# Storing the output of an attention and expert layer from two queues, half the rows on each

## The chip, the cores and the metric

The kernel runs on all 8 cores of one Trainium2 chip. Every core runs the same program on its own 128 query rows and talks to no other core. The metric is the device time in microseconds (us) of the slowest core, as the median of a few runs.

## What is computed

One layer of a transformer for x of 4 x 256 rows with 128 features: cross-attention with 16 heads of 8 features against a context, then a feed-forward part with 32 routed experts (the best 8 per row count) and one shared expert, both added to their input:

```python
x = x + attention(layernorm(x), ctx_1024, ctx_1024, mask, w_q, w_k, w_v, w_o, b_o)
x = x + ffn(layernorm(x), gate_w, gate_bias, expert_gate, expert_up, expert_down,
            shared_gate, shared_up, shared_down)
return x
# ffn: weights of the top 8 of 32 experts (sigmoid scores, best 2 of 4 groups), times 2.5;
#      sum over experts of weight * (silu(x @ wg.T) * (x @ wu.T)) @ wd.T, plus the shared expert
```

Each core returns 128 rows of 128 float32 numbers, 64 KB.

## The kernel before

The program is written engine by engine: each engine has its own list of instructions (`@block.sync` is SP, SyncE; `@block.scalar` is ACT, ScalarE; `@block.vector` is DVE, VectorE; `@block.tensor` is PE, TensorE; `@block.gpsimd` is POOL), and semaphores are all that orders one list against another. Nothing is scheduled by a planner.

In the order of time: SP queues all loads but one (lines 211 to 218), and ACT queues `k_in` (line 455), the only transfer on ACT's queue. Then come the projections, the scores, the exponentials (line 466) and the products with the values (line 314), in eight units of two heads. The feed-forward part works with the 2176 hidden features on the partitions, in six groups (`FFN_GROUPS`): gate products (line 403) and up products (line 411) on TensorE, the function silu on ACT (line 518), the products of gate, up and expert weight on VectorE (lines 619 and 627), and the down product (line 429), 17 pairs of tiles that TensorE sums up in `o_ps`, 34 matrix instructions in the trace.

The end is a single file. When the last down product is done, VectorE adds `x1` and writes `y_sb`, 128 partitions by 128 numbers (line 677), and raises the semaphore `y_ready`. SP has waited for that since its last load was queued. It then starts one transfer of the whole tile to `out` (line 220), which raises the semaphore `stored` by 16 when it has landed, and SP waits for 16 (line 221). Behind that every engine leaves its list: it drains what it has in work and meets the others at a barrier, and then the program ends. In the trace this leaving has line 65, which isn't a line of the kernel. ACT's last work is the last silu at line 518; behind it nothing stands on ACT but the leaving.

Of the kernel before, what the change touches and what calls it, by code (L numbers as in the profile page):

```python
# [21 lines left out]
P = 128  # L22
# [41 lines left out]
def build(nc, x, kpack, qpack, vpack, rows, mask, wgT, wuT, wdT, out):  # L64
    with ExitStack() as ctx:
        def sb(name, shape, dt=F32):
            return ctx.enter_context(nc.sbuf_tensor(name, shape, dt))
# [4 lines left out]
        def sem(name):  # L72
            return ctx.enter_context(nc.semaphore(name))
# [54 lines left out]
        y_sb = sb("y_sb", [P, D])  # L128
# [33 lines left out]
        g_ready, u_ready, gate_ready = sem("g_ready"), sem("u_ready"), sem("gate_ready")  # L162
        up_copied, gu_ready, pool_gu_ready = sem("up_copied"), sem("gu_ready"), sem("pool_gu_ready")
        hid_ready, wb_ps = sem("hid_ready"), sem("wb_ps")
        down_done, y_ready, stored = sem("down_done"), sem("y_ready"), sem("stored")

        def copied(u):

# [12 lines left out]
        def g_place(k):  # L181
            return t_ps[:, k % GATE_RING, 0:FFN_GROUPS[k][1] * P]

        def u_place(k):
            if k == 0:
                return o_ps[:, 2 * P:3 * P]
            first, count = FFN_GROUPS[k]
            return s_ps[:, first // 4, first % 4 * P:(first % 4 + count) * P]

        def t_bank(u):  # L190
            return t_ps[:, u % T_RING, :]
# [5 lines left out]
        def s_place(u, i):  # L197

            return s_bank(u)[:, i * S:(i + 1) * S]

        def t_place(u, i):

            if u == UNITS - 1 and i == 0:
                return s_bank(UNITS - BATCH + 1)[:, 0:KC * P].rearrange("k (c q) -> k c q", c=KC)
            return t_bank(u).rearrange("k (c i q) -> k c i q", c=KC, i=UH)[:, :, i, :]
# [3 lines left out]
        @block.sync  # L209
        def _(sp):  # L210
            sp.dma_start(x_sb[:, :], x).then_inc(d_x, 16)
            sp.dma_start(q_in[:, :], qpack).then_inc(d_q, 16)
            sp.dma_start(mask_sb[:, :], mask).then_inc(d_mask, 16)
            sp.dma_start(v_in[:, :], vpack).then_inc(d_v, 16)
            sp.dma_start(row_sb[:, :], rows.partition_broadcast(P)).then_inc(d_rows, 16)
            sp.dma_start(wg_sb[:, :], wgT).then_inc(d_wg, 16)
            sp.dma_start(wu_sb[:, :], wuT).then_inc(d_wu, 16)
            sp.dma_start(wd_sb[:, :, :], wdT).then_inc(d_wd, 16)
            sp.wait_ge(y_ready, 1)
            sp.dma_start(out, y_sb[:, :]).then_inc(stored, 16)  # L220
            sp.wait_ge(stored, 16)

        @block.gpsimd
        def _(pool):
# [228 lines left out]
        @block.scalar  # L453
        def _(act):
            act.dma_start(k_in[:, :], kpack).then_inc(d_k, 16)

            nc.scalar.activation(tiny[:, :], ones[:, 0:1], ACT.Exp)

            act.wait_ge(k_ps, 1)
            nc.scalar.activation(kT[:, :], k_place, ACT.Copy).then_inc(kT_ready, 1)  # L460

            def exponentials(u):
                act.wait_ge(top_ready, u + 1)
                for i in range(UH):
                    h = UH * u + i
                    nc.scalar.activation(prob[:, u, i, :], s_place(u, i),  # L466
                                         ACT.Exp, bias=minus_top[:, h:h + 1],
                                         accum_out=z[:, h:h + 1]).then_inc(p_ready, 1)

            def turned_copy(u):  # L470
                act.wait_ge(turned, u + 1)
                if u == UNITS - 1:
                    nc.scalar.activation(probT[:, u, :, P:2 * P], t_place(u, 1), ACT.Copy).then_inc(pT_act, 1)
                    return
                nc.scalar.activation(probT[:, u, :, :].rearrange("k c q -> k (c q)"), t_bank(u),
                                     ACT.Copy).then_inc(pT_act, 1)

            def place_values():

                act.wait_ge(v_ps, 1)  # L480
                act.wait_ge(pool_set, 1)
                for c in range(KC):
                    placed = v_wide[:, c, :].rearrange("p (s w) -> p s w", s=NGRP)[:, :, 0:P].rearrange(
                        "p s (r w) -> p s r w", r=GH)[:, :, :, 0:DK]
                    nc.scalar.activation(placed, v_place[:, c * P:(c + 1) * P].rearrange("p (s r d) -> p s r d", s=NGRP, d=DK),
                                         ACT.Copy).then_inc(v_ready, 1)

            exponentials(0)
            exponentials(1)
            exponentials(2)  # L490
            exponentials(3)
            turned_copy(1)
            place_values()
            exponentials(4)
            exponentials(5)
            exponentials(6)
            exponentials(7)
            turned_copy(6)
            turned_copy(7)
            act.wait_ge(zT_ps, 1)  # L500
            nc.scalar.activation(zT[:, :], m_ps[:, 0:P], ACT.Copy).then_inc(zT_ready, 1)

            act.wait_ge(x1cT_ps, 1)
            nc.scalar.activation(x1cT[:, :], x1cT_place, ACT.Copy).then_inc(x1cT_ready, 1)

            act.wait_ge(stats2_ready, 1)
            nc.scalar.activation(x1[:, :], m_ps[:, 0:D], ACT.Copy).then_inc(x1_ready, 1)

            act.wait_ge(logit_ready, 1)
            act.wait_ge(minus_rstd2_ready, 1)  # L510
            nc.scalar.activation(eneg[:, :], logit_place, ACT.Exp, scale=minus_rstd2[:, :]).then_inc(eneg_ready, 1)
            nc.scalar.activation(tiny[:, :], ones[:, 0:1], ACT.Silu)

            act.wait_ge(u_ready, UP_ORDER.index(POOL_GROUP) + 1)
            nc.scalar.activation(up_sb[:, :], u_place(POOL_GROUP), ACT.Copy).then_inc(up_copied, 1)
            for k, (_, count) in enumerate(FFN_GROUPS):
                act.wait_ge(g_ready, k + 1)
                nc.scalar.activation(gate[:, k, 0:count * P], g_place(k), ACT.Silu).then_inc(gate_ready, 1)  # L518

        @block.vector  # L520
        def _(dve):
# [207 lines left out]
```

## Time and profile before

| | us |
|---|---|
| median of 3 runs | 41.14 (41.08 to 41.18) |
| the profiled execution, device time | 40.95 |
| its span on the slowest core, core 5 | 39.2 |
| spans of the 8 cores | 38.0 to 39.2 |

The profiled execution took 40.95 us, and the slowest core's first to last instruction fill 39.2 us of it, so 1.75 us lie around the span. It was 0.19 us below the median of the runs. All times inside the trace count from the start of the span of core 5.

In the trace "SPq" and "ACTq" are the sequencers of SP and ACT: a row with DMA_DIRECT2D is the time in which the sequencer starts a transfer, not the transfer itself. "To landing" counts from the start of that row to the last increment of the transfer's semaphore.

### The profile page before, as it was taken

What the parts mean: (1) busy time and instruction counts of PE and PEld (TensorE: products, weight loads), DVE (VectorE), ACT (ScalarE), POOL (GpSimd) and SP (SyncE); (2) the same over time, 40 slices, a digit from 0 to 9 for tenths busy, and PEclk for the clock granted to TensorE, in tenths of its full rate; (3) what the DMA queues carried; (4) which work ended last, traced back from release to release, by engine and by line L of the source; (5) the groups of instructions that cost most, each with busy time, mean ns of one, the idle gap of its engine ahead of it and who ended that gap; (6) DMA issues with size and microseconds to landing.
All of it is one profiled execution on the core that took longest, in us unless ns stands there. A gap on an engine that the chain in (4) does not pass through costs nothing.

```text
span 39.2 us, 748 instructions; the slowest of 8 cores (38.0 to 39.2 us)
## 1 busy us (share of the span) xinstructions
PE 33.1 (85%) x273; PEld 23.6 (60%) x273; DVE 21.5 (55%) x67; ACT 17.0 (43%) x53; POOL 6.5 (16%) x15
## 2 busy tenths in 40 slices
PE   2999999699929979829999996999999979999600
PEld 1333233445605346528767784999999959999400
DVE  0004240270499902999989026258886789797200
ACT  0860003000069999499875504196625664100000
POOL 4800500904000060000004100500000009400000
PEclk9999999999999999999999999999999999999999
DMA  0169779999999899610000000000100000000010
GB/s 0 16 235 262 41 132 219 230 338 338 364 347 347 302 356 347 267 44 0 17 0 0 0 0 0 0 0 0 25 0 0 0 0 0 0 8 0 0 41 26
DMA packets 1444, 4.21 MB, mean 108 GB/s; under 512 B 160, under 2 KB 1056, under 8 KB 1056
## 3 DMA queue, kind: packets, MB, share of 16 engines
q1 hardware_dynamic: 1296, 3.97, 34.6%
q10 hardware_dynamic: 144, 0.20, 1.4%
q8 instruction: 2, 0.03, 0.4%
q14 instruction: 2, 0.02, 0.1%
HBM read 4.10 MB, written 0.07 MB: 106 GB/s over the span
## 4 chain that ended last, share of the span: by engine, by line
PE 74%; ACT 9%; DVE 8%; issue 1%
PE s_ps L325 13%; PE o_ps L429 10%; PE s_ps L411 9%; PE t_ps L403 9%; PE o_ps L314 7%; ACT prob L466 7%; PE t_ps L286 6%; PE s_ps L272 5%; DVE minus_top L549 5%; PE s_ps L259 4%; PE t_ps L330 3%; DVE probT L555 2%; ACT gate L518 2%; PE t_ps L336 1%; PE s_ps L379 1%
## 5 line engine op out<-in xcount | busy, mean ns | idle before, releaser
L466 ACT ACTIVATE prob<-s_ps,minus_top 128x256 f32<-128x256 f32 x16 | 7.3, 480 | 5.4 <-DVE minus_top L549 5.3
L549 DVE TENSOR_REDUCE minus_top<-s_ps 128x2 f32<-128x512 f32 x8 | 5.1, 684 | 3.3 <-PE s_ps L272 3.3
L286 PE MATMUL t_ps<-q_in,prob 128*128 128x128 f32 x30 | 5.2, 288 | 1.7 <-DVE probT L555 0.9
L325 PE MATMUL s_ps<-const-bfloat16-1.0 128*32 128x512 bf16 x13 | 5.0, 553 | 0.8 <-PEq L721 0.8
L286 PEld LDWEIGHTS t_ps<-q_in,prob 128*128 128x128 f32 x30 | 3.1, 141 | 3.7 <-ACT prob L466 1.6
L403 PE MATMUL t_ps<-x2T,wg_sb 128*128 128x128 f32 x34 | 4.5, 278 | 0.2 <-ACT gate L518 0.2
L403 PEld LDWEIGHTS t_ps<-x2T,wg_sb 128*128 128x128 f32 x34 | 4.1, 192 | 0.4 <-ACT gate L518 0.4
L429 PE MATMUL o_ps<-wd_sb,hid 128*128 128x128 f32 x34 | 4.0, 275 | 0.0
L411 PE MATMUL s_ps<-x1cT,wu_sb 128*128 128x128 f32 x32 | 3.9, 278 | 0.0
L429 PEld LDWEIGHTS o_ps<-wd_sb,hid 128*128 128x128 f32 x34 | 3.9, 192 | 0.0
L518 ACT ACTIVATE gate<-t_ps 128x512 f32<-128x512 f32 (+2 forms) x6 | 2.7, 472 | 2.6 <-PE t_ps L403 2.6
L411 PEld LDWEIGHTS s_ps<-x1cT,wu_sb 128*128 128x128 f32 x32 | 3.7, 192 | 0.0
L325 PEld LDWEIGHTS s_ps<-const-bfloat16-1.0 128*32 128x32 bf16 x13 | 1.5, 127 | 3.6 <-issue 3.3
L555 DVE COPY probT<-t_ps 128x512 f32<-128x512 f32 x5 | 3.4, 682 | 0.1
L466 ACT ACTIVATION_READ_ACCUMULATOR prob<-s_ps,minus_top 128x1 f32 x16 | 3.4, 212 | 0.0
L619 DVE TENSOR_TENSOR hid<-gw_sb,s_ps 128x512 f32<-128x512 f32 (+1 forms) x5 | 2.8, 579 | 0.4 <-POOL gw_sb L254 0.3
L314 PE MATMUL o_ps<-probT,v_wide 128*32 128x128 f32 x64 | 3.0, 278 | 0.0
L259 PE MATMUL s_ps<-bias,identb 128*128 128x512 bf16 x8 | 2.4, 379 | 0.3 <-ACT prob L466 0.3
L627 DVE TENSOR_TENSOR gw_sb<-s_ps,gate 128x512 f32<-128x512 f32 (+1 forms) x4 | 2.2, 554 | 0.6 <-ACT gate L518 0.6
L254 POOL TENSOR_TENSOR gw_sb<-gate,up_sb 128x512 f32<-128x512 f32 x1 | 1.3, 1276 | 7.4 <-ACT gate L518 7.4
L314 PEld LDWEIGHTS o_ps<-probT,v_wide 128*32 128x32 f32 x64 | 2.1, 109 | 0.6 <-issue 0.3
L272 PE MATMUL s_ps<-kT,q_placed 32*128 32x256 f32 x32 | 2.3, 400 | 0.0
(98 smaller groups left out, 34.8 us busy)
## 6 DMA issues: line engine op xcount, KB each, us to landing
wg_sb<-in_wgT SPq DMA_DIRECT2D x1, 1088.0 KB, 8.6
wu_sb<-in_wuT SPq DMA_DIRECT2D x1, 1088.0 KB, 11.5
wd_sb<-in_wdT SPq DMA_DIRECT2D x1, 1088.0 KB, 14.0
k_in<-in_kpack ACTq DMA_DIRECT2D x1, 192.0 KB, 2.9
v_in<-in_vpack SPq DMA_DIRECT2D x1, 144.0 KB, 5.1
q_in<-in_qpack SPq DMA_DIRECT2D x1, 130.0 KB, 2.8
mask_sb<-in_mask SPq DMA_DIRECT2D x1, 128.0 KB, 5.1
row_sb<-in_rows SPq DMA_DIRECT2D x1, 80.0 KB, 6.3
```

Of the source, the lines that this page charges most:

```text
L259: nc.tensor.matmul(place, identb[:, :], bias[:, :].unsqueeze(1).broadcast_to([P, heads, S]), start=True, stop=False, skip_group_check=True)
L272: last = nc.tensor.matmul(s_place(BATCH * b + j, i), q_placed[rows_of, UH * b + i, :], kT[rows_of, :], start=False, stop=True, skip_group_ ...
L286: last = nc.tensor.transpose(t_place(u, i)[:, c, :], prob[:, u, i, c * P:(c + 1) * P], ident)
L314: last = nc.tensor.matmul(o_ps[ROWS * r:ROWS * (r + 1), 0:P], v_wide[:, c, slot * P + ROWS * r:slot * P + ROWS * (r + 1)], probT[:, u, c, ...
L325: nc.tensor.matmul(bank[0:ROWS, :], ones[:, 0:ROWS], ones, start=True, stop=True, skip_group_check=True)
L403: last = nc.tensor.matmul(g_place(k)[:, i * P:(i + 1) * P], wg_sb[:, (first + i) * P:(first + i + 1) * P], x2T[:, :], start=True, stop=True)
L411: last = nc.tensor.matmul(u_place(k)[:, i * P:(i + 1) * P], wu_sb[:, (first + i) * P:(first + i + 1) * P], (x1cT if k else x2T)[:, :], sta ...
L429: last = nc.tensor.matmul(o_ps[:, 0:D], hid[:, k, i * P:(i + 1) * P], wd_sb[:, first + i, :], start=(k == 0), stop=(k == NFG - 1 and i == ...
L466: nc.scalar.activation(prob[:, u, i, :], s_place(u, i), ACT.Exp, bias=minus_top[:, h:h + 1], accum_out=z[:, h:h + 1]).then_inc(p_ready, 1)
L518: nc.scalar.activation(gate[:, k, 0:count * P], g_place(k), ACT.Silu).then_inc(gate_ready, 1)
L549: nc.vector.tensor_reduce(minus_top[:, UH * u:UH * (u + 1)], s_bank(u).rearrange("q (i k) -> q i k", k=S), AX.X, ALU.max, negate=True).the ...
L555: nc.vector.tensor_copy(probT[:, u, :, :].rearrange("k c q -> k (c q)"), t_bank(u)).then_inc(pT_dve, 1)
```

## The change

The output tile is stored by two transfers of 64 partitions each. SP's transfer takes the rows 0 to 63, and ACT's transfer, at the end of ACT's list, takes the rows 64 to 127. Both wait for `y_ready`. Each raises a semaphore of its own by 16 (`stored` and `stored_by_act`), and SP waits for both. ACT itself doesn't wait for its transfer.

```diff
-        down_done, y_ready, stored = sem("down_done"), sem("y_ready"), sem("stored")
+        down_done, y_ready = sem("down_done"), sem("y_ready")
+        stored, stored_by_act = sem("stored"), sem("stored_by_act")
...
             sp.wait_ge(y_ready, 1)
-            sp.dma_start(out, y_sb[:, :]).then_inc(stored, 16)
+            sp.dma_start(out[0:P // 2, :], y_sb[0:P // 2, :]).then_inc(stored, 16)
             sp.wait_ge(stored, 16)
+            sp.wait_ge(stored_by_act, 16)
...
                 nc.scalar.activation(gate[:, k, 0:count * P], g_place(k), ACT.Silu).then_inc(gate_ready, 1)
+            act.wait_ge(y_ready, 1)
+            act.dma_start(out[P // 2:P, :], y_sb[P // 2:P, :]).then_inc(stored_by_act, 16)
```

On ACT, the end of its list before, from the load of the table for silu on (the branch with line 65 is the leaving):

```order
L512 ACT_TABLE_LOAD
L512 ACTIVATE tiny<-const-bfloat16-1.0 128x1
L515 ACTIVATE up_sb<-s_ps 128x512 [waits u_ready]
L518 ACTIVATE gate<-t_ps 128x128 [waits g_ready]
L518 ACTIVATE gate<-t_ps 128x512 [waits g_ready] x3
L518 ACTIVATE gate<-t_ps 128x256 [waits g_ready] x2
L65 UNCONDITIONAL_BRANCH
```

And the same place now, where the line numbers are higher by two:

```order
L514 ACT_TABLE_LOAD
L514 ACTIVATE tiny<-const-bfloat16-1.0 128x1
L517 ACTIVATE up_sb<-s_ps 128x512 [waits u_ready]
L520 ACTIVATE gate<-t_ps 128x128 [waits g_ready]
L520 ACTIVATE gate<-t_ps 128x512 [waits g_ready] x3
L520 ACTIVATE gate<-t_ps 128x256 [waits g_ready] x2
L522 DMA out<-y_sb 64x128 [waits y_ready]
L65 UNCONDITIONAL_BRANCH
```

One transfer came in between the last silu and the leaving; nothing else on ACT moved. On SP, the end of its list before, from the first of the three weight loads on:

```order
L216 DMA wg_sb<-in_wgT 128x2176
L217 DMA wu_sb<-in_wuT 128x2176
L218 DMA wd_sb<-in_wdT 128x2176
L220 DMA out<-y_sb 128x128 [waits y_ready]
L65 UNCONDITIONAL_BRANCH [waits stored]
```

And now:

```order
L217 DMA wg_sb<-in_wgT 128x2176
L218 DMA wu_sb<-in_wuT 128x2176
L219 DMA wd_sb<-in_wdT 128x2176
L221 DMA out<-y_sb 64x128 [waits y_ready]
L65 UNCONDITIONAL_BRANCH [waits stored_by_act,stored]
```

The transfer at the end of SP's list moves 64 rows where it moved 128, and the leaving waits for two semaphores. The lists of TensorE, VectorE and GpSimd are the same.

## Rows read from the trace of the kernel before

**Rows 1.** Page, the span in 40 slices: busy tenths of TensorE and of the DMA engines.

```profile
PE   2999999699929979829999996999999979999600
...
DMA  0169779999999899610000000000100000000010
```

**Rows 2.** Chain that ended last, from 33 us on: start us, us, what.

```profile
33.03 3.81 PE o_ps L429 x34
...
36.86 0.29 DVE y_sb L677
```

**Rows 3.** Timeline of SP's sequencer: start us, us, engine line op out<-in.

```profile
37.18 0.35 SPq L220 DMA_DIRECT2D out<-y_sb  x1
```

**Rows 4.** Waits of SP's sequencer: waited for, us in total, times, longest.

```profile
SPq L65 <- DMA out<-y_sb: 1.3, 1, 1.3
```

**Rows 5.** DMA issues: out<-in queue op xcount, KB each, us from issue to landing.

```profile
k_in<-in_kpack ACTq DMA_DIRECT2D x1, 192.0 KB, 2.9
...
x_sb<-in_x SPq DMA_DIRECT2D x1, 64.0 KB, 2.7
out<-y_sb SPq DMA_DIRECT2D x1, 64.0 KB, 1.6
```

**Rows 6.** Stretches: length, PE, PEld, DVE, ACT, POOL busy, clock, DMA share, GB/s.

```profile
37.18:37.53 0.35, 0.00 (x0) 0.00 (x0) 0.00 (x0) 0.00 (x0) 0.00 (x0) 1.00 0.00 0
37.53:37.95 0.42, 0.00 (x0) 0.00 (x0) 0.00 (x0) 0.00 (x0) 0.00 (x0) 1.00 0.00 0
37.95:38.45 0.50, 0.00 (x0) 0.00 (x0) 0.00 (x0) 0.00 (x0) 0.00 (x0) 1.00 0.45 131
38.45:38.78 0.33, 0.00 (x0) 0.00 (x0) 0.00 (x0) 0.00 (x0) 0.00 (x0) 1.00 0.00 0
38.78:39.20 0.42, 0.00 (x0) 0.00 (x0) 0.00 (x0) 0.00 (x0) 0.00 (x0) 1.00 0.00 0
```

**Rows 7.** DMA queues of the page (q1 is SP's, q10 ACT's): packets, MB, share.

```profile
q1 hardware_dynamic: 1296, 3.97, 34.6%
q10 hardware_dynamic: 144, 0.20, 1.4%
```

**Rows 8.** Timeline of ACT, its last row; columns as in rows 3.

```profile
33.07 0.38 ACT L518 ACTIVATE gate<-t_ps 128x256 f32<-128x256 f32 x1 [0.52 <-PE t_ps L403]
```

**Rows 9.** Leaving, line 65: ns min/median/max, first and last start us.

```profile
L65 POOLq EVENT_SEMAPHORE  x2: 17/17/17, 39.0 to 39.1; - x2
...
L65 ACTq DRAIN  x1: 414/414/414, 33.1 to 33.1; - x1
```

**Rows 10.** Issues of three transfers by their lines, columns as in rows 9.

```profile
L455 ACTq DMA_DIRECT2D k_in<-in_kpack x1: 396/396/396, 0.7 to 0.7; - x1
...
L211 SPq DMA_DIRECT2D x_sb<-in_x x1: 377/377/377, 0.7 to 0.7; - x1
...
L220 SPq DMA_DIRECT2D out<-y_sb x1: 348/348/348, 37.2 to 37.2; - x1
```

**Rows 11.** Stretches of 0.05 us while the output moves, columns as in rows 6.

```profile
38.10:38.15 0.05, 0.00 (x0) 0.00 (x0) 0.00 (x0) 0.00 (x0) 0.00 (x0) 1.00 0.87 266
...
38.20:38.25 0.05, 0.00 (x0) 0.00 (x0) 0.00 (x0) 0.00 (x0) 0.00 (x0) 1.00 0.86 246
38.25:38.30 0.05, 0.00 (x0) 0.00 (x0) 0.00 (x0) 0.00 (x0) 0.00 (x0) 1.00 0.39 103
```

**Rows 12.** DMA issues of core 0 and of core 4, columns as in rows 5.

```profile
out<-y_sb SPq DMA_DIRECT2D x1, 64.0 KB, 1.5
...
out<-y_sb SPq DMA_DIRECT2D x1, 64.0 KB, 1.7
```

**Rows 13.** Stretches after the first transfers were started, columns as in rows 6.

```profile
0.70:1.70 1.00, 0.94 (x3) 0.42 (x4) 0.00 (x0) 0.55 (x1) 0.98 (x3) 1.00 0.00 0
1.70:2.30 0.60, 0.60 (x3) 0.17 (x2) 0.00 (x0) 0.60 (x1) 0.13 (x3) 1.00 0.32 47
2.30:3.30 1.00, 1.00 (x4) 0.33 (x3) 0.00 (x0) 0.33 (x2) 0.00 (x0) 1.00 0.98 341
```

## The prediction

> **What bounds the kernel now.** I read the page's slices first, to see which part of the kernel the change can touch at all. TensorE is busy nearly everywhere up to 37 us, and in the last two slices, 1.96 us, it does nothing; in one of them the DMA engines move something [rows 1]. The change touches nothing ahead of that, so the question is what the last 2 us are made of. The chain of waits gives what stands in front: the down products fill 33.03 to 36.84 us, and the sum of line 677 then takes 0.29 us and ends at 37.15 [rows 2]. From there on all is the store and the leaving. SP starts the transfer at 37.18, 0.03 us after VectorE's end, and that takes its sequencer 0.35 us [rows 3]. It then waits 1.3 us for the landing [rows 4], which comes 1.6 us after the start of the issue [rows 5].
>
> The windows cut this tail of 2.02 us into five pieces [rows 6]: 0.35 us of issuing, 0.42 us in which nothing moves yet, 0.50 us in which the 64 KB move, 0.33 us between the last packet and the semaphore's last increment, and 0.42 us of leaving. Only the third depends on bytes for certain. In it the 16 DMA engines are busy 0.45 of 0.50 us, so 0.45 x 0.50 = 0.225 us each. A transfer makes 9 packets per engine: nine transfers on SP's queue made 1296 packets, ACT's one made 144, so each is 144 whatever its size, and 144 / 16 = 9 [rows 7]. With 128 rows that is 8 packets of data and one more per engine; one packet takes 0.225 / 9 = 0.025 us.
>
> **The change part by part.** First ACT's list. ACT's last silu ends at 33.07 + 0.38 = 33.45 us [rows 8], and the new wait begins there, 3.7 us before `y_ready` comes. Behind it on ACT stands only the leaving, and nobody waits for ACT there before SP is through: ACT would be free at about 37.18 + 0.40 = 37.6 us, and SP gets its landing at 37.18 + 1.6 = 38.8 [rows 3, 5]. The drain of 0.41 us that ACT has at 33.1 [rows 9] lies in the same cover. Cost on the path: nothing, unless ACT's part of the transfer is late by itself. If the cover were gone the price would be that drain, 0.41 us.
>
> The issue. The halves are issued at the same time by two sequencers. What an issue of 64 rows takes is not in the trace. From above: issues of two queues in the same moment are there once, at the start, with 396 ns on ACT and 377 ns on SP, where SP's lone issue of the output takes 348 [rows 10]; the later of the two would then end 396 - 348 = 48 ns later than now. From below: in the pair at the start, ACT's took 19 ns more than SP's for three times the bytes and the same number of packets [rows 5, 10], so bytes hardly count, but the number of rows was always 128, and half the rows might take half of it, 0.17 us less. I take +0.05, since the pair at the start is the only row in which both queues issue at once.
>
> The movement. Bytes and engines are the same. Each engine now gets 4 data packets and one more from each queue, 10 where it had 9. At 0.025 us a packet that is +0.025 us. The other bound: while the transfer runs, the engines are 0.87 busy in the middle and 0.39 from 38.25 us on [rows 11], and the stretch is longer than the mean busy time, 0.50 against 0.225, because some start and some end late [rows 6]. If two queues fill all engines evenly from the start, up to 0.50 - 0.225 - 0.025 = 0.25 us could go. I take a fifth of that, -0.05, since at a share of 0.87 the engines are the limit in the middle, and only the edges are open.
>
> The Trainium skill speaks against the change here: "DMA: Bandwidth & Descriptors", section Rules for kernel authors, says that copies of two disjoint halves of the partitions aren't worth making, since either half spreads over all 16 DMA engines and they share these. The share of 0.87 in the middle bears it out; by that rule alone the -0.05 is gone, and the sum below would be 0.095 instead of 0.045 us.
>
> The landing. 0.33 us from the last packet to the semaphore, for one queue. It stays for each half; SP needs the later of the two. Over the eight cores this store's landing takes from 1.5 to 1.7 us [rows 12], but that is between cores; on one core the later of two should be off by a small part. I take 0, with +0.05 as the upper bound and 0 as the lower, since a maximum of two can't come earlier than either.
>
> SP's second wait. The leaving waits for two semaphores. One semaphore instruction takes 17 ns [rows 9]. I take +0.02; it is 0 if ACT's half lands first and the wait is on the same instruction.
>
> The sum: 0.05 (issue) + 0.025 (packets) - 0.05 (edges) + 0 (later of two) + 0.02 (second wait) = +0.045 us. On the profiled execution's own 40.95 us that makes 40.995; its span of 39.2 becomes about 39.25. The median of the runs is 0.19 us higher, and 41.14 + 0.045 = 41.18 us. In words: no change that can be measured. A measurement of this kernel can tell about 0.2% from no change, 0.08 us.
>
> **The rivals.**
>
> Second half generated behind the first (slower). If whatever turns an issue into packets serves one queue at a time, ACT's half only begins when SP's is done. For it: behind the double issue at the start nothing moves until 1.70 us, 1.0 us after the issue, and until 2.30 only 47 GB/s [rows 13], where the lone output had its first packets 0.77 us after its issue [rows 6]; and all landings there took 2.7 us and more [rows 5]. Against it: both issues took under 0.4 us, and neither shows a wait for the other [rows 10]; and those are loads, eight cores starting cold. The price is at least 1.0 - 0.77 = 0.23 us, and at most a whole issue, 0.35 us. The second half's own movement is shorter by at most half the busy time, 0.225 / 2 = 0.11 us, so 0.12 to 0.35 us remain, 41.26 to 41.49; likeliest 41.35. It decides as soon as the delay of the second half is larger than those 0.11 us.
>
> The Trainium skill states such a rule: "Perfetto Trace Analysis", section DMA Instruction — HWDGE (DVE, Sync), draws a unit that makes the descriptors, shared by the issuing sequencers and locked by one at a time, with the time of waiting for the lock inside the reported issue. By that one of the two issues at the start should have come out long, and 396 beside 377 ns don't show it.
>
> Smaller halves finish sooner (faster). If the time ahead of the first packet (0.42 us) or the issue grows with rows, or the late starters vanish, the gain is up to 0.17 on the issue and up to 0.25 on the movement, though not both in full. For it: the stretch of moving is twice as long as the busy time in it [rows 6]. Against it: the issue didn't care about bytes, and the middle of the transfer is full [rows 11]. With all of the edges gone the sum is 0.05 + 0.025 + 0.02 - 0.25 = -0.155 us, 40.98; with the issue's half as well it is -0.17 + 0.025 + 0.02 - 0.25 = -0.375 us, 40.77. I give it 40.98.
>
> The change doesn't do what it says: if ACT's issue came late because ACT was still busy, the halves would run one behind the other. ACT is idle from 33.45 us [rows 8], so I give this nothing.
>
> **How the numbers follow.** No measurable change, between 41.06 and 41.22: 0.46, predicted at 41.18. Second half delayed, or the small terms (issue 0.05, packets 0.025, wait 0.02, later of two 0.05) all falling on the dear side, 0.145 in sum without the gain: 0.35, of which the delay itself 0.18. Faster by the edges or the issue: 0.19. The range of 8 in 10 runs from 41.00, which leaves out the far end of the faster case, to 41.40, which takes in the lower half of the delay. The predicted time is that of the first case.
>
> **What the profile of the changed kernel would show.** ACT's row of line 522 should start within 0.05 us of SP's of line 221, both between 0.34 and 0.40 us long; if one is 0.5 or more, the second rival's lock is real. The page should show 1296 - 144 + 80 = 1232 packets on SP's queue and 144 + 80 = 224 on ACT's, 16 more in all. The first packets should come 0.75 to 0.85 us after the issue and the stretch of moving should be 0.4 to 0.5 us long; under 0.35 speaks for the faster case, two humps for the slower one. Both landings should be 1.6 to 1.7 us; the wait of SP's leaving should be about 1.3 us, and from the landing to the end about 0.42 to 0.44. The prediction is wrong if a landing is under 1.5 or over 1.8 us, or if anything ahead of 37.15 us moved.

## The result and the profile after

| | before | changed |
|---|---|---|
| median of the runs made together | 41.11 us | 41.64 us |
| the profiled execution | 40.95 us | 41.64 us |
| its span on the slowest core | 39.2 us (core 5) | 39.9 us (core 4) |
| from the end of the sum in `y_sb` to the end of the span, mean of 8 cores | 1.99 us | 2.54 us |

The ratio is 1.0139 (95% interval 1.0098 to 1.0179): the changed kernel is slower by 0.53 us. The prediction, 41.18 us in a range of 41.0 to 41.4, is wrong. In some executions, whatever the kernel, two or more cores show a clock of about 0.95 and the time is some per cent longer; the ratios leave out the executions that this lengthened.

The last line of the table is the number to follow. I call it the tail. It grew by 0.55 us (1.95 to 2.10 us on the eight cores before, 2.50 to 2.59 after), as much as the loss. Tails, and the first and last packets named below, are taken from the start and end times of the trace, which are in ns; the spans as printed are rounded to 0.1 us.

What stands ahead of the tail is the same work. The chain of waits of the changed kernel, core 4 (answers to [rows 2]; line numbers are higher by two, and by four on VectorE; columns: start us, us, what):

```profile
33.17 3.81 PE o_ps L431 x34
36.98 0.02 issue
37.00 0.29 DVE y_sb L681
```

The down products take 3.81 us and the sum 0.29 as before. The sum ends at 37.29 us here and at 37.15 in [rows 2]. Over the eight cores it ended between 35.99 and 37.15 us before (mean 36.82), and between 36.36 and 37.29 now (mean 36.98). Kernels further down that differ from the changed one only behind the sum have means from 36.43 to 36.97, so a shift of this size is scatter.

The queues on the page of the changed kernel (answers to [rows 7]):

```profile
q1 hardware_dynamic: 1232, 3.93, 32.9%
q10 hardware_dynamic: 224, 0.23, 1.7%
```

1232 and 224 packets are what the split should make: 80 packets for each half. Now the issues, from the timelines of SP's and of ACT's sequencer (answer to [rows 3]):

```profile
37.32 0.53 SPq L221 DMA_DIRECT2D out<-y_sb  x1
```

```profile
37.32 0.55 ACTq L522 DMA_DIRECT2D out<-y_sb  x1
```

Both start at once, so ACT isn't late. But each issue takes 0.53 to 0.55 us, where the whole tile took 0.35. On the other seven cores it is the same (0.53 and 0.55 to 0.56). The landings, from the DMA issues (answer to [rows 5]), and the waits of SP's sequencer (answer to [rows 4]):

```profile
out<-y_sb SPq DMA_DIRECT2D x1, 32.0 KB, 1.8
out<-y_sb ACTq DMA_DIRECT2D x1, 32.0 KB, 2.1
```

```profile
SPq L223 <- DMA out<-y_sb: 1.6, 1, 1.6
```

SP's half lands 1.8 us after its start and ACT's after 2.1; over the eight cores it is 1.8 to 1.9 and 2.0 to 2.1, against 1.5 to 1.7 for the whole. The last row also shows that a wait has an instruction of its own now, with line 223; before, the leaving with line 65 held the only one. The stretches of the tail (answers to [rows 6]; length, five engines busy, clock, DMA share, GB/s):

```profile
37.32:37.87 0.55, 0.00 (x0) 0.00 (x0) 0.00 (x0) 0.00 (x0) 0.00 (x0) 1.00 0.00 0
37.87:38.45 0.58, 0.00 (x0) 0.00 (x0) 0.00 (x0) 0.00 (x0) 0.00 (x0) 1.00 0.00 0
38.45:38.75 0.30, 0.00 (x0) 0.00 (x0) 0.00 (x0) 0.00 (x0) 0.00 (x0) 1.00 0.45 108
38.75:39.10 0.35, 0.00 (x0) 0.00 (x0) 0.00 (x0) 0.00 (x0) 0.00 (x0) 1.00 0.40 95
```

and a finer cut (answers to [rows 11]):

```profile
38.60:38.65 0.05, 0.00 (x0) 0.00 (x0) 0.00 (x0) 0.00 (x0) 0.00 (x0) 1.00 0.73 174
38.65:38.70 0.05, 0.00 (x0) 0.00 (x0) 0.00 (x0) 0.00 (x0) 0.00 (x0) 1.00 0.55 123
38.70:38.75 0.05, 0.00 (x0) 0.00 (x0) 0.00 (x0) 0.00 (x0) 0.00 (x0) 1.00 0.22 52
38.75:38.80 0.05, 0.00 (x0) 0.00 (x0) 0.00 (x0) 0.00 (x0) 0.00 (x0) 1.00 0.38 92
38.80:38.85 0.05, 0.00 (x0) 0.00 (x0) 0.00 (x0) 0.00 (x0) 0.00 (x0) 1.00 0.67 164
```

In this second fence the engines dip to a share of 0.22 between two humps. The edges of such windows are coarse, and the even cores differ from the odd ones, so a core is best compared with itself. Core 4 before, from its own issue at 36.87 us on, and core 4 of the changed kernel with closer edges:

```profile
37.22:37.71 0.49, 0.00 (x0) 0.00 (x0) 0.00 (x0) 0.00 (x0) 0.00 (x0) 1.00 0.00 0
37.71:38.07 0.36, 0.00 (x0) 0.00 (x0) 0.00 (x0) 0.00 (x0) 0.00 (x0) 1.00 0.63 182
```

```profile
38.48:39.06 0.58, 0.00 (x0) 0.00 (x0) 0.00 (x0) 0.00 (x0) 0.00 (x0) 1.00 0.47 113
```

From the start and end of each packet in the trace, by queue:

| us | even cores | odd cores |
|---|---|---|
| before: first packet after the start of SP's issue | 0.84 to 0.85 | 0.80 |
| before: first to last packet | 0.35 to 0.36 | 0.43 to 0.44 |
| changed: first packet after the start of SP's issue | 1.17 to 1.18 | 1.12 |
| changed: ACT's first packet behind SP's first | 0.26 to 0.27 | 0.16 to 0.17 |
| changed: first to last packet of SP's half, and of ACT's | 0.30 to 0.31 | 0.39 |
| changed: first to last packet of both together | 0.57 | 0.56 |

Three things are to be seen. The first packet comes 0.32 to 0.33 us later than before on the same core, nearly twice the 0.18 us that the issue itself grew by. Then ACT's packets begin 0.16 to 0.27 us behind SP's, though the two issues started within 0.01 us of each other; on the even cores SP's are nearly through by then (the two humps), on the odd ones the two halves overlap. And from the last packet to the end of the span it is 0.80 us on average, where it was 0.75.

### The profile page after: what moved, and what is told of

It is laid out like the page before. It is cut to its first block, busy times and chain, and to the rows that moved or that the text cites. A ratio compares the mean times of both kernels' runs of the same rounds, so it can differ in the third digit from the quotient of the medians.

```text
span 39.9 us, 750 instructions; the slowest of 8 cores (38.9 to 39.9 us)
## 1 busy us (share of the span) xinstructions
PE 33.3 (83%) x273; PEld 23.7 (59%) x273; DVE 21.5 (54%) x67; ACT 17.0 (43%) x53; POOL 6.5 (16%) x15
## 3 DMA queue, kind: packets, MB, share of 16 engines
q1 hardware_dynamic: 1232, 3.93, 32.9%
## 4 chain that ended last, share of the span: by engine, by line
PE 73%; ACT 9%; DVE 8%; issue 1%
PE s_ps L327 13%; PE o_ps L431 10%; PE s_ps L413 9%; PE t_ps L405 9%; PE o_ps L316 7%; ACT prob L468 7%; PE t_ps L288 6%; PE s_ps L274 5%; DVE minus_top L553 5%; PE s_ps L261 4%; PE t_ps L332 3%; DVE probT L559 2%; ACT gate L520 2%; PE t_ps L338 1%; PE s_ps L381 1%
```

## The experiments

Three suspicions came out of that. The two issues disturb each other because they start in the same moment (called theory 1 below), a transfer of 64 rows is dear by itself (theory 2), or ACT's queue is slow (theory 3). For each kernel I give the mean tail of the eight cores. It is read from one profiled execution, in which the tails of one kernel lie within 0.2 us of each other, so that it tells terms of 0.1 us apart where a single time doesn't.

**One half alone.** Rows 0 to 63 by SP, nothing by ACT.

```diff
-            sp.wait_ge(stored_by_act, 16)
...
-            act.wait_ge(y_ready, 1)
-            act.dma_start(out[P // 2:P, :], y_sb[P // 2:P, :]).then_inc(stored_by_act, 16)
```

> SP stores rows 0 to 63 alone; the rows 64 to 127 of each core are not stored, and ACT issues nothing at the end. Theory 1 (two issues in the same moment get in each other's way): alone, the issue takes 0.35 us or less and the landing comes 1.5 to 1.6 us after its start, so that the tail from the end of the sum into y_sb is 1.9 to 2.0 us. Theory 2 (a transfer of 64 rows is dear by itself, 0.53 us of issue): the issue takes 0.53 us and the landing 1.8 us. Theory 3 (only ACT's queue is late): as theory 1 for SP.

Its core 6, stretches from the issue on:

```profile
37.36:37.89 0.53, 0.00 (x0) 0.00 (x0) 0.00 (x0) 0.00 (x0) 0.00 (x0) 1.00 0.00 0
37.89:38.50 0.61, 0.00 (x0) 0.00 (x0) 0.00 (x0) 0.00 (x0) 0.00 (x0) 1.00 0.00 0
38.50:38.82 0.32, 0.00 (x0) 0.00 (x0) 0.00 (x0) 0.00 (x0) 0.00 (x0) 1.00 0.42 103
```

and with closer edges, beside core 6 of the kernel before:

```profile
38.53:38.84 0.31, 0.00 (x0) 0.00 (x0) 0.00 (x0) 0.00 (x0) 0.00 (x0) 1.00 0.44 106
```

```profile
37.72:38.08 0.36, 0.00 (x0) 0.00 (x0) 0.00 (x0) 0.00 (x0) 0.00 (x0) 1.00 0.63 182
```

With nobody beside it the issue still takes 0.53 us and the landing 1.8, and the first packet comes at the same 1.17 or 1.12 us after the start as in the changed kernel. The tail is 2.24 us on average, 0.25 more than with the whole tile, for half of the bytes. Core by core, 0.32 us are lost ahead of the first packet, and the movement gives back only 0.05 (0.30 us instead of 0.35 on the even cores, 0.39 instead of 0.43 on the odd ones). Theory 2 has this part; theory 1 had expected 0.35 us of issue.

**The whole tile by ACT.**

```diff
-            sp.wait_ge(y_ready, 1)
-            sp.dma_start(out[0:P // 2, :], y_sb[0:P // 2, :]).then_inc(stored, 16)
-            sp.wait_ge(stored, 16)
...
-            act.dma_start(out[P // 2:P, :], y_sb[P // 2:P, :]).then_inc(stored_by_act, 16)
+            act.dma_start(out, y_sb[:, :]).then_inc(stored_by_act, 16)
```

> The whole tile in one transfer, from ACT's queue instead of SP's; SP only waits for the landing. Theory 1 (two issues in the same moment): ACT's issue takes 0.35 to 0.40 us and lands 1.6 to 1.65 us after its start, the time is that of before within 0.1 us. Theory 3 (ACT's queue is late by itself): landing after 1.9 to 2.1 us and 0.3 to 0.5 us more in all. Theory 2 (64 rows are dear): as theory 1.

```profile
37.45 0.35 ACTq L519 DMA_DIRECT2D out<-y_sb  x1
```

0.35 us of issue, landings of 1.6 to 1.7 us, a tail of 2.04 and 41.19 us beside 41.12 of the kernel before, one execution each. ACT's queue is as good as SP's; the third suspicion falls.

**Both halves by SP, one behind the other.**

```diff
             sp.dma_start(out[0:P // 2, :], y_sb[0:P // 2, :]).then_inc(stored, 16)
+            sp.dma_start(out[P // 2:P, :], y_sb[P // 2:P, :]).then_inc(stored_by_act, 16)
...
-            act.wait_ge(y_ready, 1)
-            act.dma_start(out[P // 2:P, :], y_sb[P // 2:P, :]).then_inc(stored_by_act, 16)
```

> Both halves from SP's queue, one issue behind the other, two semaphores. Theory 1: the first issue takes 0.35 us and lands after 1.5 to 1.6; the second starts about 0.40 us later (0.42 us issues at the start of the kernel), and the store ends 0.40 to 0.45 us later than before, about as late as with the two queues. Theory 2: both issues take 0.53 us, and the store ends 0.7 us later than before. Theory 3: as theory 1 and better than the two queues.

```profile
37.20 0.53 SPq L221 DMA_DIRECT2D out<-y_sb  x1
37.76 0.59 SPq L222 DMA_DIRECT2D out<-y_sb  x1
```

The tail is 2.93 us, 0.94 over the whole tile, more than theory 2 had said (0.7). That had counted the longer issues alone. The tail of a half alone, 2.24, the second issue's start 0.56 us later, its 0.05 us more of length (0.57 to 0.59) and the second wait of 0.06 us (below) make 2.91. Against this, two queues do save something: 2.93 - 2.54 = 0.39 us. They only save it from a cost that the cut brought in.

**ACT's half later, so that the issues don't meet.**

```diff
             act.wait_ge(y_ready, 1)
+            for n in range(3):
+                nc.scalar.activation(tiny[:, :], ones[:, 0:1], ACT.Silu).then_inc(late, 1)
+                act.wait_ge(late, n + 1)
             act.dma_start(out[P // 2:P, :], y_sb[P // 2:P, :]).then_inc(stored_by_act, 16)
```

> As the changed kernel, but ACT issues its half only after three small activations one after another, some 0.7 us behind SP's issue, so that the two don't meet. Theory 1: both issues take 0.35 to 0.40 us, SP's half lands after 1.5 to 1.6 us and ACT's 1.5 to 1.7 us after its own start. Theory 2: both issues stay at 0.53 us and SP's landing at 1.8. Theory 3: ACT's landing stays at 2.0 to 2.1 us after its own start while SP's is short.

```profile
37.45 0.53 SPq L222 DMA_DIRECT2D out<-y_sb  x1
38.16 0.53 ACTq L526 DMA_DIRECT2D out<-y_sb  x1
```

Issued 0.71 us apart, both issues take 0.53 us, and both halves land 1.8 us after their own start (one core 1.9 for ACT). ACT's first packet comes 0.72 us behind SP's, which is no more than the distance of the issues. The tail is 3.02 us. So the issue's 0.53 us is the price of 64 rows, and the 0.1 to 0.3 us by which ACT's landing was later, 2.0 to 2.1 against 1.8 to 1.9, is the price of meeting. These are two terms.

The halves also share the 16 DMA engines, and that could have been the second term. The packets speak against it: SP's half and ACT's each take 0.30 us (even cores) or 0.39 us (odd ones) from first to last packet, alone or together, though on the odd cores they overlap, with shares up to 0.99 (core 3 of the changed kernel):

```profile
38.65:38.70 0.05, 0.00 (x0) 0.00 (x0) 0.00 (x0) 0.00 (x0) 0.00 (x0) 1.00 0.99 236
```

What is late is ACT's first packet, not the pace of the packets.

**What makes a transfer dear.** Ten stores of different shapes by SP, each issued when the one ahead has landed.

```diff
-            sp.dma_start(out, y_sb[:, :]).then_inc(stored, 16)
-            sp.wait_ge(stored, 16)
+            sp.dma_start(out[0:P, 0:D], y_sb[0:P, 0:D]).then_inc(stored, 16)
+            sp.wait_ge(stored, 16)
+            sp.dma_start(out[0:P // 2, 0:D], y_sb[0:P // 2, 0:D]).then_inc(stored, 16)
+            sp.wait_ge(stored, 32)
...
```

> A measurement: SP stores the output ten times, each time waiting for the landing before the next issue: 128 rows, rows 0 to 63, rows 64 to 127, 96 rows, 112, 32, 16, then 128 rows of 64 numbers, 64 rows of 64 numbers, and 128 rows again. Theory A (the cost hangs on having less than 128 rows): 128 rows 0.35 us of issue in all three places, 64 rows on either side 0.53, and 96, 112, 32 and 16 rows also near 0.53. Theory B (it grows as the rows get fewer): 112 and 96 rows between 0.35 and 0.53, 32 and 16 above 0.53. Theory C (it hangs on bytes, or on the slice of the tensor and not on rows): 128 rows of 64 numbers take 0.53 too. Landing after 1.6 us where the issue takes 0.35, after 1.8 where it takes 0.53.

The ten rows of SP's timeline, in the order of the shapes just named:

```profile
37.30 0.35 SPq L220 DMA_DIRECT2D out<-y_sb  x1
38.86 0.53 SPq L222 DMA_DIRECT2D out<-y_sb  x1
40.70 0.47 SPq L224 DMA_DIRECT2D out<-y_sb  x1
42.48 0.36 SPq L226 DMA_DIRECT2D out<-y_sb  x1
44.02 0.33 SPq L228 DMA_DIRECT2D out<-y_sb  x1
45.61 0.31 SPq L230 DMA_DIRECT2D out<-y_sb  x1
47.00 0.32 SPq L232 DMA_DIRECT2D out<-y_sb  x1
48.35 0.35 SPq L234 DMA_DIRECT2D out<-y_sb  x1
49.84 0.47 SPq L236 DMA_DIRECT2D out<-y_sb  x1
51.55 0.35 SPq L238 DMA_DIRECT2D out<-y_sb  x1
```

None of the three theories stands. It isn't less than 128 rows: 96 take 0.36, 112 take 0.33. It doesn't grow as rows get fewer: 32 take 0.31 and 16 take 0.32. It isn't bytes or the slice: 128 rows of 64 numbers take 0.35. Only the three transfers of 64 rows take 0.47 to 0.53, even the one of 64 numbers a row, which moves as many bytes as that of 32 whole rows.

**64 rows again, elsewhere and as a load.** The same way of measuring, with rows 32 to 95 and loads of `x` into a tile that nothing reads.

```diff
+        spare = sb("spare", [P, D])
...
+            sp.dma_start(out[32:96, :], y_sb[32:96, :]).then_inc(stored, 16)
+            sp.wait_ge(stored, 16)
...
+            sp.dma_start(spare[0:P // 2, :], x[0:P // 2, :]).then_inc(stored, 16)
+            sp.wait_ge(stored, 96)
...
```

> A measurement: behind the sum SP runs one transfer after another, each waiting for the landing of the one ahead: stores of rows 32 to 95 (64 rows), of 128, 80, 48 rows and rows 0 to 63, then loads of 64, 96 and 128 rows of x into a tile that nothing reads. If exactly 64 rows make the issue dear, wherever they start and whichever way they go: 0.47 to 0.53 us for the two stores and the load of 64 rows, 0.31 to 0.38 for all others. If it is a matter of stores: the load of 64 rows takes 0.35 to 0.40. If it is a matter of where the rows start: rows 32 to 95 differ from rows 0 to 63.

```profile
37.16 0.63 SPq L221 DMA_DIRECT2D out<-y_sb  x1
39.06 0.36 SPq L223 DMA_DIRECT2D out<-y_sb  x1
40.66 0.35 SPq L225 DMA_DIRECT2D out<-y_sb  x1
42.20 0.33 SPq L227 DMA_DIRECT2D out<-y_sb  x1
43.67 0.50 SPq L229 DMA_DIRECT2D out<-y_sb  x1
45.52 0.52 SPq L231 DMA_DIRECT2D spare<-in_x  x1
47.67 0.33 SPq L233 DMA_DIRECT2D spare<-in_x  x1
49.53 0.36 SPq L235 DMA_DIRECT2D spare<-in_x  x1
```

The first, fifth and sixth move 64 rows and take 0.50 to 0.63 us, the load too; 128, 80, 48 and 96 rows take 0.33 to 0.36. Rows 32 to 95, first in this list, take 0.63 us, where rows 0 to 63 and rows 64 to 127 take 0.53 when they come first (changed kernel and the one with the halves swapped, below). So the start counts too, and so does the place in such a list: rows 0 to 63 take 0.50 as the fifth, and rows 64 to 127 took 0.47 as the third. Why 64 rows differ from their neighbours stays open: the traces show the duration and not what the sequencer does in it.

**Meeting without 64 rows.** Two cuts that keep two queues and avoid 64 rows. First by columns:

```diff
-            sp.dma_start(out[0:P // 2, :], y_sb[0:P // 2, :]).then_inc(stored, 16)
+            sp.dma_start(out[:, 0:D // 2], y_sb[:, 0:D // 2]).then_inc(stored, 16)
...
-            act.dma_start(out[P // 2:P, :], y_sb[P // 2:P, :]).then_inc(stored_by_act, 16)
+            act.dma_start(out[:, D // 2:D], y_sb[:, D // 2:D]).then_inc(stored_by_act, 16)
```

> As the changed kernel, but cut by columns: SP stores the columns 0 to 63 of all 128 rows, ACT the columns 64 to 127. Both issues keep 128 rows and still meet. If the cost of 64 rows (0.18 us of issue, 0.25 us of the tail) and the cost of meeting (0.25 to 0.3 us for the second) are two separate terms: issues of 0.35 to 0.38 us, the first landing after 1.5 to 1.6 us, the second 0.2 to 0.3 us later, the tail 2.2 to 2.3 us and the time 0.2 to 0.3 us above before. If meeting only costs where rows are 64: second landing within 0.1 us of the first, time as before within 0.1 us. The cuts are of 256 bytes, with 16 x 2 x 9 packets.

```profile
37.26 0.35 SPq L221 DMA_DIRECT2D out<-y_sb  x1
37.27 0.38 ACTq L522 DMA_DIRECT2D out<-y_sb  x1
```

The issues are back at 0.35 and 0.38 us, the landings are 1.5 to 1.7 and 1.6 to 1.9, on each core ACT's by 0.1 to 0.2 us later, and the tail is 2.22 us. The ratio to the kernel before is 1.0038 (1.0011 to 1.0064). Then 96 rows by SP and 32 by ACT:

```diff
-            sp.dma_start(out[0:P // 2, :], y_sb[0:P // 2, :]).then_inc(stored, 16)
+            sp.dma_start(out[0:96, :], y_sb[0:96, :]).then_inc(stored, 16)
...
-            act.dma_start(out[P // 2:P, :], y_sb[P // 2:P, :]).then_inc(stored_by_act, 16)
+            act.dma_start(out[96:P, :], y_sb[96:P, :]).then_inc(stored_by_act, 16)
```

> Two queues, but SP stores the rows 0 to 95 and ACT the rows 96 to 127, so that neither transfer has 64 rows. If 64 rows are the dear form and fewer or more are not: issues of 0.35 on SP and 0.32 to 0.36 us on ACT, landings of 1.5 to 1.6 and 1.6 to 1.8 us, tail 2.1 to 2.3 us, time 0.1 to 0.25 us above before. If any split is as dear: issues of 0.5 us, tail 2.5 us. A gain over the kernel before would need the later landing under 1.5 us.

```profile
out<-y_sb SPq DMA_DIRECT2D x1, 48.0 KB, 1.6
out<-y_sb ACTq DMA_DIRECT2D x1, 16.0 KB, 1.8
```

The smaller transfer lands last, after 1.8 us on all eight cores. Alone, 32 rows had landed by 1.39 us: in the ten stores the next issue begins at 47.00 us, where theirs began at 45.61 (1.39 to 1.42 over the eight cores). So meeting costs it 0.4 us here. Of this, 0.15 to 0.17 us is again ACT's first packet behind SP's. In the cut by columns the same distance is 0.11 us. There ACT's 128 rows of 64 numbers had landed alone by 48.35 to 49.84, that is 1.49 us (1.49 to 1.64 over the cores, mean 1.55), and beside SP's they land after 1.76 us on average, so meeting costs 0.2. In both cuts another part of the cost lies behind the last packet: from there to the end it is 0.92 to 0.94 us on average, against 0.80 in the changed kernel. Why stays open. The tail of the cut into 96 and 32 rows is 2.26 us, the ratio 1.0054 (1.0003 to 1.0105). Neither cut is faster than one transfer by one queue, and no kernel of this study beats the kernel before.

**Which half is late.** The changed kernel with the halves swapped.

```diff
-            sp.dma_start(out[0:P // 2, :], y_sb[0:P // 2, :]).then_inc(stored, 16)
+            sp.dma_start(out[P // 2:P, :], y_sb[P // 2:P, :]).then_inc(stored, 16)
...
-            act.dma_start(out[P // 2:P, :], y_sb[P // 2:P, :]).then_inc(stored_by_act, 16)
+            act.dma_start(out[0:P // 2, :], y_sb[0:P // 2, :]).then_inc(stored_by_act, 16)
```

> As the changed kernel, with the halves swapped: SP stores rows 64 to 127, ACT rows 0 to 63. If the queue decides which half comes last: ACT's landing stays 0.2 to 0.3 us after SP's (2.0 to 2.1 against 1.8). If the rows decide (the upper partitions are late): SP's lands after 2.0 to 2.1 us and ACT's after 1.8. The time is that of the changed kernel within 0.1 us in both cases.

```profile
out<-y_sb SPq DMA_DIRECT2D x1, 32.0 KB, 1.8
out<-y_sb ACTq DMA_DIRECT2D x1, 32.0 KB, 2.0
```

ACT's half stays the late one, with the lower rows now; the queue decides, not the rows. The tail is 2.54 us. The single time was 41.19 us, though, 0.45 below the changed kernel's median: on its slowest core the sum had ended at 36.90 us already, and over the eight cores at 36.43 on average, 0.55 earlier than in the changed kernel's profile. One time of such a kernel says little about a tail.

**One semaphore, one wait.**

```diff
-            sp.wait_ge(stored, 16)
-            sp.wait_ge(stored_by_act, 16)
+            sp.wait_ge(stored, 32)
...
-            act.dma_start(out[P // 2:P, :], y_sb[P // 2:P, :]).then_inc(stored_by_act, 16)
+            act.dma_start(out[P // 2:P, :], y_sb[P // 2:P, :]).then_inc(stored, 16)
```

> As the changed kernel, but both halves raise one semaphore and SP waits once, for 32. If the second wait costs its own instruction: 0.02 us less between the later landing and the end; otherwise nothing. Issues 0.53 and 0.55 us, landings 1.8 and 2.0 to 2.1 us as in the changed kernel, time 41.6 us.

The issues and landings are those of the changed kernel, and the tail is 2.47 us. I had expected 0.02 us less than 2.54 and saw 0.06. Since the single time was low here too (41.27 us, with the sum ended at 36.58 us on average), both kernels ran again beside the kernel before:

> The changed kernel once more, in five rounds beside the kernel before, since single times of kernels with its tail (41.19 and 41.27 us) lay well under its first median of 41.64. If its whole loss is the tail: tails of 2.5 to 2.6 us against 2.0, and a median 0.5 us above before. If part of the first difference was the scatter of the stages ahead of the tail: the same tails, but a median only 0.2 to 0.4 us above before.

> Both halves on one semaphore and one wait for 32, in five rounds. The tail was 0.08 us shorter than the changed kernel's in one look. If that is the second wait: tails of 2.43 to 2.51 us again, and a median 0.05 to 0.1 us below the changed kernel's of the same chip. If it was chance: tails of 2.5 to 2.6 us.

| | tail | ratio to before |
|---|---|---|
| changed kernel again | 2.53 us | 1.0172 (1.0104 to 1.0240) |
| one semaphore again | 2.47 us | 1.0117 (1.0068 to 1.0166) |

The changed kernel's loss is confirmed (0.7 us, with an interval of 0.4 to 1.0 that holds the tail's 0.54), and the low single times came with sums that ended earlier. The tail is 0.06 us shorter with one wait, again (2.537 and 2.474 us in the first pair of profiles, 2.533 and 2.474 in the second). The two intervals of the time overlap, so for this term the tails count. The row of that wait, in the changed kernel (ns min/median/max):

```profile
L223 SPq EVENT_SEMAPHORE  x1: 17/17/17, 39.4 to 39.4; - x1
```

and the waits of SP's sequencer with one semaphore (`e10_one_semaphore_again`):

```profile
SPq L65 <- DMA out<-y_sb: 1.6, 1, 1.6
```

With one wait, that wait is the leaving's again, as before.

## Why the prediction was wrong

The 0.55 us of tail split into three terms, each from two neighbouring lines of this table:

| step | tail, us | term |
|---|---|---|
| whole tile, one queue | 1.989 | |
| 64 rows alone, one queue | 2.244 | +0.255, a transfer of 64 rows, with half the bytes |
| 64 rows on each queue, one wait | 2.474 | +0.230, the second half, and its meeting the first |
| the changed kernel, two waits | 2.537 | +0.063, the second wait |

Read along time instead, as means of the eight cores: the first packet comes 0.32 us later, the movement takes 0.17 us longer (0.56 instead of 0.39), and from the last packet to the end it is 0.05 us more.

**The issue**, predicted +0.05 with bounds of -0.17 and +0.05: the step that failed first. The issue grew by 0.18 us and the first packet came 0.32 us later. The upper bound was taken from two issues of 128 rows each that met at the start [rows 10]; it bounded the meeting and said nothing of the 64 rows. I had written that the trace has no issue of 64 rows, and then bounded the unknown by less work only. A form that no row shows can cost more than the form that does twice the work.

My sign for the delayed second half failed with it. An issue of 0.5 us or more was to mean that the two sequencers wait for each other. They took 0.53 and 0.55, and a half with nobody beside it takes 0.53 too.

**The movement**, +0.025 for packets and -0.05 for edges: the packets came as counted (1232 and 224), but the edges gave nothing. Both halves together take 0.56 us from first to last packet, 0.17 more than the whole tile's 0.39. A part of my edges was that of the window itself: the stretch of 0.50 us in [rows 6] holds 0.43 us of packets.

**The later of two**, 0 with an upper bound of 0.05: the second half cost 0.23 us. Here the rival of the second half generated behind the first was right in kind. It gave a delay of 0.23 to 0.35 us and a net price of 0.12 to 0.35; ACT's first packet came 0.16 to 0.27 us behind SP's, and the net growth of the movement was 0.17. "Behind the first" is nearly so on the even cores only, and on the odd ones the halves overlap. I gave it 0.18, because the reported issues at the start showed no wait. They don't show it at the end either: with 128 rows on each queue the two issues took 0.35 and 0.38 us while ACT's first packet came 0.11 us behind SP's and its landing 0.1 to 0.2 us later. The delay lies behind the issue, where I hadn't looked for it. By the Trainium skill's picture in "Perfetto Trace Analysis", section DMA Instruction — HWDGE (DVE, Sync), the wait for the locked unit would lie within the reported issue; of the 0.11 to 0.27 us only 0.03 lie there in these runs, so the measurement decides for a delay behind it. What makes ACT's packets late isn't shown.

**The second wait**, +0.02: it was +0.06, in two pairs of kernels. Its row lasts 17 ns, as I had taken it, and the rest of the cost isn't in the row.

**ACT on time**, nothing: right; its issue started within 0.01 us of SP's on all cores. **Nothing moved ahead of the tail**: right within the scatter of where the sum ends, 36.43 to 36.98 us on average over kernels that are the same up to there.

The Trainium skill's rule in "DMA: Bandwidth & Descriptors", section Rules for kernel authors, that two disjoint halves aren't worth a transfer each, pointed the right way; I had taken from it a missing gain of 0.05 us (a sum of 0.095), and not a loss of 0.55. The chance of slower was 0.35, with a range that ended at 41.4 because it held the lower half of the delayed second half and no sum of that with a dearer issue.

## What to carry to other kernels

A small transfer at the end of a kernel is latency, not bytes: here 0.35 to 0.44 us of a tail of 2 us was movement, and half of the bytes alone saved 0.05 of it. Cutting it into two puts the later of two landings and a second wait on the path, and in none of the cuts into two queues did the movement get shorter (0.44 to 0.56 us on average, against 0.39). Try one transfer by one queue first, and if a cut is needed, look at the issue of the very shape in a trace, since 64 rows cost 0.47 to 0.63 us where 48, 80 and 96 cost 0.32 to 0.36. Compare a core with the same core: even and odd ones differ by 0.08 us in the movement here, more than half of the bytes saved. When the price of a form isn't in the trace, leave room above the price of the larger form as well.

## What the runs showed that I had not expected

- A transfer of exactly 64 rows is dear on these queues: 0.47 to 0.63 us of issue in all ten traces that have one, store or load, on SP and on ACT, with rows of 256 or 512 bytes. 16, 32, 48, 80, 96, 112 and 128 rows took 0.31 to 0.37 us when nothing else was issued beside them. The first packet of 64 rows (0 to 63, stored) comes 1.12 to 1.18 us after the start of the issue, that of 128 rows after 0.80 to 0.86.
- Apart from that, size hardly matters: 8 KB in 16 rows landed after 1.3 to 1.4 us, 64 KB in 128 rows after 1.5 to 1.7 (stores).
- Of two transfers issued in the same moment on SP's and ACT's queue, ACT's packets start 0.11 us (128 rows each) to 0.27 us (64 rows each) behind SP's, and ACT's landed 0.1 to 0.3 us later, in the order of the queues and not of the rows; 0.71 us apart they didn't disturb each other.
- The 64 KB of 128 rows move in 0.35 to 0.36 us on the even cores and in 0.43 to 0.44 on the odd ones, and the first packet comes 0.05 us earlier on the odd ones.
- A second semaphore wait at the end of SP's list cost 0.06 us, with a row of 17 ns.
